# No filler matmuls ahead of the first planned tasks of TensorE

### What is the reference?

```python
def _L0(x, context, ...):            # quantised attention, twice, then a GEGLU
    h1 = _ln(x, ln1_g, ln1_b)
    x = _attn(h1, h1, a1_wq, a1_wk, a1_wv, a1_wo, a1_bo, d_q1, d_k1, d_v1, d_w1) + x
    h2 = _ln(x, ln2_g, ln2_b)
    x = _attn(h2, context, a2_wq, a2_wk, a2_wv, a2_wo, a2_bo, d_q2, d_k2, d_v2, d_w2) + x
    h3 = _ln(x, ln3_g, ln3_b)
    a, g = jnp.split(h3 @ ff_w1 + ff_b1, 2, axis=-1)
    return a * jax.nn.gelu(g, approximate=False) @ ff_w2 + ff_b2 + x
...
x = _L0(x, ctx_1024, ...)
x = _L1(x, ctx_1024, ...)            # self attention, cross attention, SwiGLU
x = _L2(x, ctx_1024, ..., ctxb_2048x64, ...)   # cross attention, then a scan over the tokens:
#   s = jax.nn.silu(s @ A.T) + u_t   for each of the tokens, state of 64
x = _L3(x, ctx_1024, ...)            # attention with the softmax over the query axis, layer norm
```

### Which lines change?

The scheduler's function that counts fillers returns none when the plan is the one of layers 0 to 2 (its `begin` is not 0) and the task's planned start lies before 20 us. Real tasks, transfers and layer 3's plan are not touched by the text of the diff. The trace of before has filler matmuls at two places up to 60 us: 32 instructions from 1.92 us, and 2 instructions at 33.95 us.

```diff
@@ -37,6 +37,7 @@
 HOP, DRAIN, SWITCH = 0.14, 0.06, 1.3
 
 
+QUIET = 20.0
 LATER = {
@@ -266,6 +267,8 @@
     def fillers(self, t, begin, start):
 
         us, dense, count = self.us[t], dense_of(t), 0
+        if self.begin and start < QUIET:
+            return 0, start
         room = int(max(0.0, start - begin - SLACK) / FILL)
         while True:
             begins = max(start, begin + count * FILL)
```

### What did one profiled run look like?

One profiled execution on the slowest core, in us unless ns is written; L12 is line 12 of the kernel. 1 busy time (PEld: TensorE's weight loads), 2 busy tenths in 40 slices (PEclk: granted clock), 3 DMA queues, 4 the chain that ended last, 5 costly groups with the idle time before them and its releaser, 6 DMA issues.

```text
span 445.5 us, 12562 instructions; the slowest of 8 cores (442.9 to 445.6 us)
## 1 busy us (share of the span) xinstructions
PE 396.4 (89%) x5364; PEld 262.6 (59%) x5364; DVE 216.9 (49%) x461; ACT 214.4 (48%) x697; POOL 118.9 (27%) x234
## 2 busy tenths in 40 slices
PE   6896887667999999999799987999999999999994
PEld 5674665556888866565478875534546544444552
DVE  3767986959441363484656345421492210000476
ACT  2689854355632443646552412443545433333592
POOL 6687976424210000000000210630362220000001
PEclk9996798769899999999999999899999999999998
DMA  6899900000000000000000000000000000000001
GB/s 172 248 316 352 278 27 1 1 0 2 0 2 0 1 1 0 2 1 1 2 1 1 0 1 1 1 4 3 4 4 3 4 3 3 3 3 3 4 0 49
DMA packets 4487, 16.76 MB, mean 38 GB/s; under 512 B 950, under 2 KB 2896, under 8 KB 3536
## 3 DMA queue, kind: packets, MB, share of 16 engines
q1 hardware_dynamic: 3856, 14.65, 10.7%
q10 hardware_dynamic: 576, 1.31, 1.0%
HBM read 15.43 MB, written 0.52 MB: 36 GB/s over the span
## 4 chain that ended last, share of the span: by engine, by line
PE 69%; DVE 12%; ACT 8%; DMA 4%; issue 3%; POOL 3%; ACTq 0%; DVEq 0%; SPq 0%; POOLq 0%
PE psum L1541 28%; PE psum L1468 10%; PE psum L1274 5%; PE psum L1363 5%; PE psum L1481 4%; PE psum L1283 4%; DMA w_l<-in_w_l 4%; PE psum L1442 2%; PE psum L1389 2%; PE psum L1351 2%; POOL work L1142 2%; PE psum L1775 2%; DVE nmp L1945 2%; ACT work L2396 1%; ACT work L2426 1%
## 5 line engine op out<-in xcount | busy, mean ns | idle before, releaser
L2481 ACT ACTIVATE scanned<-psum 64x2 f32<-64x2 f32 x255 | 42.6, 167 | 78.2 <-PE psum L1541 76.1
L1541 PEld LDWEIGHTS psum<-scanned,a_pad 128*32 128x32 f32 x1020 | 37.2, 108 | 70.7 <-ACT scanned L2481 69.2
L1541 PE MATMUL psum<-w_l 128*32 128x192 f32 (+3 forms) x1136 | 72.1, 329 | 0.0
L1541 PE MATMUL psum<-scanned,a_pad 128*32 128x2 f32 x1020 | 58.3, 181 | 2.0 <-DVE scanned L2143 0.2
L1468 PE MATMUL psum<-hT,w_l 128*128 128x256 f32 (+1 forms) x256 | 46.8, 336 | 1.6 <-ACT hT L2275 1.2
L1103 POOL TENSOR_SCALAR ms<-mv 128x2 f32<-128x2 f32 (+2 forms) x18 | 4.3, 239 | 154.0 <-ACT xhat L2284 109.6
L1468 PEld LDWEIGHTS psum<-hT,w_l 128*128 128x128 f32 x256 | 38.8, 193 | 7.4 <-issue 4.4
L1363 PE MATMUL psum<-ident,work 128*128 128x128 f32 (+1 forms) x192 | 32.8, 329 | 10.6 <-DVE work L2041 4.2
L2396 ACT ACTIVATE work<-psum,nbias,qs 128x256 f32<-128x256 f32 x64 | 35.1, 593 | 8.1 <-POOL nbias L1153 8.1
L1363 PEld LDWEIGHTS psum<-ident,work 128*128 128x128 f32 (+1 forms) x192 | 27.7, 177 | 15.9 <-POOL work L1142 7.0
L1274 PE MATMUL psum<-hT,w_l 128*128 128x256 f32 (+1 forms) x112 | 28.1, 401 | 4.6 <-ACT hT L2275 3.5
(11 more groups left out here) (235 smaller groups left out, 709.1 us busy)
## 6 DMA issues: line engine op xcount, KB each, us to landing
w_l<-in_w_l SPq DMA_DIRECT2D x2, 3072.0 KB, 27.6
w_l<-in_w_l SPq DMA_DIRECT2D x4, 1024.0 KB, 19.0
w_l<-in_w_l ACTq DMA_DIRECT2D x2, 512.0 KB, 7.7
w<-in_w_l SPq DMA_DIRECT2D x1, 1024.0 KB, 37.7
rows<-in_rows SPq DMA_DIRECT2D x1, 768.0 KB, 5.8
out<-work SPq DMA_DIRECT2D x4, 128.0 KB, 1.8
rows<-in_rows SPq DMA_DIRECT2D x1, 384.0 KB, 38.3
scanned<-in_w_drive SPq DMA_DIRECT2D x1, 320.0 KB, 35.6
```

Of the source, the lines that this page charges most:

```text
L1541: mm = eng.matmul(out[cut], weights[:, cut], moving, start=start, stop=stop, skip_group_check=True)
L2481: eng.activation(G[0:STATE, :, n + 1], z[0:STATE, n, :], ACT.Silu) \
```

### How fast was the old version?

| | |
|---|---|
| measured time, median of 2 runs | 447.69 us (447.52 to 447.87) |
| time of the profiled execution | 447.3 us |
| its span, slowest core | 445.6 us |
| spans of the 8 cores | 442.9 to 445.6 us |
| mean granted TensorE clock of the cores | 0.953 to 0.969 |
| busy: TensorE matmul, weight load | 396.4 us (89%), 262.6 us (59%) |
| busy: VectorE, ScalarE, GpSimd | 216.9, 214.4, 118.9 us |
| filler matmuls (L1014) in the whole execution | 98 instructions |
| share of the chain that ended last | PE 69%, DVE 12%, ACT 8%, DMA 4%, issue 3%, POOL 3% |

### Faster or slower?

The kernel needs nearly the same time, 0.41% more.

| | before | changed |
|---|---|---|
| median | 447.79 us (9 runs, 447.07 to 448.14) | 449.47 us (10 runs, 448.76 to 450.76) |
| ratio to before | | 1.0041, 95% interval 1.003 to 1.0052 |
| spans of the 8 cores, profiled execution | 442.9 to 445.6 us | 444.8 to 447.7 us |
| PE busy, instructions | 396.4 us, 5364 | 393.5 us, 5332 |

The loss is 449.47 - 447.79 = 1.7 us.

What follows compares the result with a forecast made beforehand. The start was taken as bound by the GpSimd and VectorE chain, then by the first real matmuls at the lower clock: +0.3 us and +1.7 us make +2.0 us, less 0.2 us, giving 449.5 us, range 447.3 to 451.8.

Steps and rivals of the forecast that it cites:

- What the change takes off the path: nothing: Before the first transposes: 5.42 us of fillers cost nothing, as the first real task waits for VectorE until 8.14 us.
- the first real matmuls run at half pace: Kernel start: TensorE starts at 1.2 GHz for some 3.4 us of matmuls; without fillers the real tasks pay for this.
- Transposes: +0.3 us estimated: First four transposes, 0.65 us before: estimated to take 0.3 us more at half pace.
- The block of queries and keys: +1.7 us estimated: 16 matmuls after the transposes: some 7.4 run slow, at 0.46 us each instead of 0.23 us, adding 1.7 us.
- a slow stretch of 3.4 us: Kernel start: the lower clock level was taken to last some 3.4 us of matmuls.
- The dearer case: Queries, keys and values: the lower clock holds through all 16 matmuls and the values, time nearer 452 us.
- The delay goes through: Path after queries and keys: it goes on through VectorE, GpSimd and the scores without slack, so +2.0 us passes on.
- the 0.2 us: Taken off the 2.0 us: waits on the other entry and on weights absorb part of the delay.
- The order of tasks stays: Whole plan: task order should stay, since no other fillers stand before 33.95 us.
- The way to the other side: Near 36 us: 2 us of delay shorten the 0.50 clock stretch on the slowest core, giving the loss back, 446.8 us.

### Why was the prediction right?

- **What the change takes off the path: nothing.** It was said that the 5.42 us of fillers lie before the first transposes, which wait for VectorE at 8.14 us either way. Right on seven of the eight cores: without the fillers the transposes begin at 8.23 us. PE is busy 2.9 us less, and none of that is on the path. On one core the fillers lasted 6.55 us and had put the queries off by 0.12 us. The start 0.09 us later was not foreseen; with 32 tiny instructions in the fillers' place it was 8.14 us again, and its reason is open.
- **Main cause: the first real matmuls run at half pace.** It was said that TensorE starts at the lower of its two clock levels (1.2 instead of 2.4 GHz) and that the fillers had served to raise it. Right. On the slowest core fillers before 5 us last 421 ns each, those from 5.4 us 275 ns; without them the first matmuls of the queries last 634 ns each and the last of the keys 379 ns, and queries and keys together take 5.46 us instead of 3.69 us. This is what the change costs: 0.44 us in the transposes and 1.77 us in that block, on the path. With 32 tiny instructions in the fillers' place (32 weight columns, 2 moving columns) the kernel took 449.5 us and the block of queries and keys 5.56 us, with half of the fillers 449.67 us: that TensorE has executed something is not enough. With three fillers in the wait just before the block it took 4.28 to 5.70 us on the eight cores instead of 5.14 to 6.68 us, so what ran before it sets its pace.
- **The sizes, in part by luck.** Transposes: +0.3 us estimated, without a working (half pace taken at its word gives +0.65 us), 1.09 - 0.65 = +0.44 us measured. The block of queries and keys: +1.7 us estimated, 5.46 - 3.69 = +1.77 us on the core that is the slowest in both profiles. With the 0.09 us that is 2.30 us against 2.0 us. But the estimate took a slow stretch of 3.4 us, read on that one core, and counted it from the start of the queries alone. In the same trace of the kernel before, the fillers turn fast at 5.2 us on one core and at 7.6 us on another, so the stretch lasts 3.3 to 5.7 us. After the change it shows in the block: up to 6.68 us, +3.0 us, and +2.1 us on the mean of the eight cores, with 7 to 14 of the 16 matmuls slow. A single sum for all cores did not foresee that. The dearer case, a low clock through all 16 and the values (near 452 us), occurred on no core: the values took 1.89 us on all. The Trainium skill, page "TensorE: Matmul & The Clock Gate", Part 1, says that the number of slow matmuls at a kernel's start changes from run to run of the same kernel. This trace shows the like between the cores of one execution, with 5.14 to 6.68 us for the same block.
- **The delay goes through, less a fifth.** It was said that the path goes on through VectorE, GpSimd and the scores with no slack, less 0.2 us. On the slowest core that is right in size: 2.30 us at the first maxima of the scores, 2.14 us at 52 us, 2.1 us at the end of its span. On the mean of the eight cores the values begin 2.65 us late, and 2.2 us of it are left at the end of that execution, 1.7 us in the medians, where 1.8 us were forecast. So the forecast of the time was met by a delay that was larger than estimated and a loss on the way that was larger too. Shown apart from the low clock: with the early fillers kept and the queries put off by 4.6 us through more fillers, at the high clock, the kernel took 451.49 us, 3.7 us more. So about four fifths of a delay here arrive. The reason given for the 0.2 us was waits on the other entry and on weights. By 36 us the mean delay had fallen from 2.65 to 2.39 us, 0 to 0.3 us on each of seven cores; the rest is the eighth, which was 1 us late by itself in the kernel before. Which wait took it is not shown. The later 0.2 us went between there and 118 us, where the cores drift apart in stretches at a clock of 0.50.
- **The order of tasks stays.** Right: the same tasks and banks on all engines. No task had been placed later for a filler's sake.
- **The way to the other side did not happen.** It was that a shifted low-clock stretch near 36 us gets shorter on the slowest core and returns the loss. On the slowest core it did not: its clock from 36 to 60 us was 0.72 before and after. Something of the kind shows on single cores: core 1, with a block 1.5 us longer than core 6's, ended 0.2 us sooner, with a clock of 0.74 against 0.66 from 80 to 100 us. It evens out cores, and does not return the mean loss: 446.6 us of span after the change against 444.5 us.

### What carries over to other kernels?

Work for TensorE that nobody waits for is not waste when it ends just before the first matmuls of the critical path: here 16 filler matmuls of 128x128 bought 1.7 us, and 8 of them, or 16 tiny ones, bought nothing of the time. Price such a change by the first blocks of real matmuls, at the lower pace against the higher, and check that the path behind them has no slack. A partial cure can be worth less than it looks at the block: three fillers in a wait cut it from 5.14 to 6.68 us down to 4.28 to 5.70 us on the eight cores, and the time moved by 0.2 us only, as the gain of 0.85 us still there at 36 us was gone by 118 us in the one execution traced. And read such a stretch on every core, not on one: the trace of the kernel before already showed 3.3 us of it on one core and 5.7 us on another.

### What did the runs show of the hardware that had not been expected?

- The granted clock in the windows reads 1.00 from the start of the execution, also between 1.9 and 5 us, where a filler lasts 421 ns instead of 275 ns. The duration of like matmuls shows the level there, the record does not. That it is the lower level is read from such durations: 16 matmuls at 0.44 us each where they are slow against 0.23 us, and later eight transposes in 1.94 us where the record reads 0.50 against 1.07 us at 1.00. The Trainium skill, page "TensorE: Matmul & The Clock Gate", Part 1, warns that the records of the clock in a trace have been seen to be unreliable; this trace agrees for its first microseconds.
- The moment at which the pace doubles differs between the cores of one execution: the same 16 matmuls, begun within 0.03 us of each other, took 5.14 us on one core and 6.68 us on another. In the kernel before they took 3.69 us on all eight, as the pace had doubled among the fillers on each of them, between 5.2 and 7.6 us.
- With eight fillers, over by 5.7 us, four of the eight cores had a high clock in the transposes at 8.14 us (0.66 to 0.68 us), and the clock was low in the block behind them (5.09 to 6.34 us instead of 3.69). On two of the four every filler instruction had still run at the slow pace (421 to 582 ns), so there it rose between 5.7 and 8.14 us, while TensorE stood idle.
